# GpSimd takes the shift by the maximum for the four 512-column tiles of each attention step

### Which function is being tuned?

```python
q, k, val = (proj(Wq), proj(Wk), proj(Wv))           # b, 16 heads, 512, 16
R_hat = (1.0 + jnp.exp(vv)) / (1.0 + jnp.exp(vv - wv * R))
scores = jax.nn.relu(jnp.einsum('bhqd,bhkd->bhqk', q, k)) * R_hat[None]
causal = jnp.triu(jnp.ones((n, n), dtype=bool), k=1)
scores = jnp.where(causal[None, None], -jnp.inf, scores)
attn = jax.nn.softmax(scores / np.sqrt(hd).astype(x.dtype), axis=-1)
ctx = jnp.einsum('bhqk,bhkd->bhqd', attn, val)
```

### What was edited?

GpSimd does the shift for the four units that are one 512-column tile (`LONG`, units 0, 2, 5 and 7 of the ten), right after VectorE's maximum for them, and tells it with a semaphore of its own, `pooled`. VectorE keeps the twelve shifts of the other six units. TensorE's `turn` waits for `pooled` or `relued` by the kind of the unit, VectorE's `maximum` waits for `pooled` before it writes into a buffer that GpSimd has read, and GpSimd's copy of the values now stands between the second and the third of its shifts.

```diff
+    LONG = [u for u in range(NU) if units[u][0][1] == T - 1]
+    ALL = list(range(NU))
+    SHORT = [u for u in ALL if u not in LONG]
...
+        def upto(which, n, u):
+
+            return n * len(which) + sum(v <= u for v in which)
...
-                def step(n, s, ahead=True):
-                    if ahead:
-                        values(n + 1, 1 - s)
+                def shift(n, u):
+                    hold(pool, maxed, n * NU + (u + 1))
+                    slot_free(pool, turned, n, u)
+                    pool.sem_inc(held, 1)
+                    r = u % SLOTS
+                    nc.gpsimd.tensor_scalar(shifted[:, r, :], scaled[:, r, :], 0.0, top[:, r, 0:1], ALU.max,
+                                            ALU.subtract).then_inc(pooled, 1)
+
+                def step(n, s):
+                    for u in LONG[:2]:
+                        shift(n, u)
+                    values(n, s)
+                    for u in LONG[2:]:
+                        shift(n, u)
...
                 def maximum(n, u, g):
+                    if (u - SLOTS) % NU in LONG and (u >= SLOTS or not isinstance(n, int) or n):
+
+                        hold(dve, pooled, upto(LONG, n if u >= SLOTS else n - 1, (u - SLOTS) % NU))
                     hold(dve, scores, n * NU + (u + 1))
...
                     for u in range(NU):
                         maximum(n, u, g)
-                        if u:
+                        if u and u - 1 in SHORT:
                             shift(n, u - 1)
-                        elif prev:
+                        elif not u and prev:
                             shift(n - 1, NU - 1)
...
                 def turn(n, s, u):
-                    pe.wait_ge(relued, n * NU + (u + 1))
+                    pe.wait_ge(pooled if u in LONG else relued, upto(LONG if u in LONG else SHORT, n, u))
```

More of the change, by code:

```diff
@@ L588, in attend @@
         relued = kit.sem("relued")
+        pooled = kit.sem("pooled")
         turned = kit.sem("turned")
@@ L682, in _ @@
                                         fill=0.0, base=0, channel_multiplier=1).then_inc(future_set, 1)
-                values(0, 0)
                 step(0, 0)
-                pairs(pool, 1, STEPS - 1, step)
-                step(STEPS - 1, (STEPS - 1) % 2, ahead=False)
+                step(1, 1)
+                pairs(pool, 2, STEPS, step)
             @block_.vector
```

### What does the profiler show before the change?

The page is one execution under the profiler, slowest core; times in us unless marked ns, Lnnn a source line. Parts: engine busy times, 40 slices in busy tenths (PEclk is TensorE's granted clock), DMA queues, the critical chain, the costliest instruction groups (busy, mean ns, idle before and its releaser), DMA issues. The chain is left out here.

```text
span 1590.6 us, 36229 instructions
## 1 busy us (share of the span) xinstructions
PE 1425.0 (90%) x9827; PEld 926.3 (58%) x9847; DVE 1226.8 (77%) x4455; ACT 740.2 (47%) x1720; POOL 411.8 (26%) x447
## 2 busy tenths in 40 slices
PE   7899969999999999999999984789996499969997
PEld 4566636666666666666666652556664265636665
DVE  5877659999999999999999973678886455514444
ACT  2344425655555555555555550223333277733232
POOL 2454510000000000000000000467776200057773
PEclk9999979999999999999999995677665699989998
DMA  5855453333433343333332314976562444445552
GB/s 179 291 194 177 158 152 99 87 98 86 125 86 99 86 125 86 99 86 99 86 99 86 98 53 133 208 256 223 192 217 80 135 145 143 142 126 170 169 170 91
DMA packets 167134, 216.17 MB, mean 136 GB/s; under 512 B 22176, under 2 KB 123184, under 8 KB 167088
## 3 DMA queue, kind: packets, MB, share of 16 engines
q1 hardware_dynamic: 124496, 167.90, 35.9%
q10 hardware_dynamic: 31920, 28.06, 5.3%
q0 software_dynamic: 10672, 19.68, 4.6%
HBM read 133.17 MB, written 85.28 MB: 137 GB/s over the span
## 5 line engine op out<-in xcount | busy, mean ns | idle before, releaser
L826 ACT ACTIVATE att_prob<-att_t 128x512 f32<-128x512 f32 (+3 forms) x1024 | 401.5, 438 | 317.1 <-PE att_t L757 313.4
L695 DVE CUSTOM_DVE_ANT_0 att_scaled<-att_s,att_table 128x512 f32<-128x512 f32 (+3 forms) x1024 | 460.1, 473 | 16.4 <-PE att_s L741 16.4
L754 PE MATMUL att_t<-ident,att_shifted 128*128 128x128 f32 x2560 | 419.3, 277 | 15.8 <-DVE att_shifted L706 15.3
L706 DVE TENSOR_SCALAR att_shifted<-att_scaled,att_top 128x512 f32<-128x512 f32 (+3 forms) x1024 | 350.7, 370 | 0.0
L754 PEld LDWEIGHTS att_t<-ident,att_shifted 128*128 128x128 f32 x2560 | 297.4, 141 | 77.6 <-issue 35.1
L741 PE MATMUL att_s<-att_K,att_Q 96*128 96x512 bf16 (+3 forms) x1024 | 247.9, 304 | 14.2 <-DMA att_K<-k_d 14.2
L757 PE MATMUL att_t<-att_future,att_identb 128*128 128x128 bf16 x1024 | 224.1, 219 | 0.0
L668 POOL COPY att_V<-V_all 128x256 f32 (+1 forms) x64 | 25.7, 402 | 698.6 <-PE att_o L770 698.6
L770 PE MATMUL att_o<-att_prob,att_V 128*32 128x512 f32 (+3 forms) x2048 | 190.3, 444 | 1.3 <-ACT att_ctxT L804 1.3
L1676 POOL DMA_INDIRECT merge_routed<-done_d,slot x128 | 126.3, 986 | 196.6 <-POOLq L1463 157.9
L741 PEld LDWEIGHTS att_s<-att_K,att_Q 96*128 96x128 bf16 x1024 | 77.0, 98 | 149.3 <-issue 81.4
(11 more groups left out here) (155 smaller groups left out, 1716.6 us busy)
## 6 DMA issues: line engine op xcount, KB each, us to landing
ctx_d<-att_ctxT ACTq DMA_DIRECT2D x64, 256.0 KB, 2.0
q_d<-proj_part SPq DMA_DIRECT2D x32, 384.0 KB, 2.5
k_d<-proj_part SPq DMA_DIRECT2D x32, 384.0 KB, 2.6
att_Q<-q_d SPq DMA_DIRECT2D x64, 192.0 KB, 3.0
att_K<-k_d SPq DMA_DIRECT2D x64, 192.0 KB, 3.4
exp_rows<-region_d ACTq DMA_DIRECT2D x39, 256.0 KB, 2.8
done_d<-exp_y SPq DMA_DIRECT2D x39, 256.0 KB, 2.2
proj_x<-in_x SPq DMA_DIRECT2D x16, 512.0 KB, 4.9
```

What stands on the lines that cost most here:

```text
L695: last = nc.vector.tensor_tensor_reduce(scaled[:, r, c:c + w], s_ps[r][:, c:c + w], table[:, g, h, N - w:N], 1.0, 0.0, ALU.mult, ALU.max, ...
L706: last = nc.vector.tensor_scalar(shifted[:, r, c:c + w], scaled[:, r, c:c + w], 0.0, top[:, r, i:i + 1], ALU.max, ALU.subtract)
L754: last = nc.tensor.matmul(t_ps[u % 2][:, c:c + P], shifted[:, u % SLOTS, c:c + P], ident[:, :], start=True, stop=c not in diagonal, is_tra ...
L826: nc.scalar.activation(out, src, ACT.Exp).then_inc(exped, 1)
```

### What were the times without the change?

| what | value |
|---|---|
| median of 3 runs | 1588.75 us (1587.99 to 1595.16) |
| the profiled execution | 1592.37 us, span 1590.6 us |
| TensorE matmul busy | 1425.0 us (90%) |
| VectorE busy | 1226.8 us (77%) |
| ScalarE busy | 740.2 us (47%) |
| GpSimd busy | 411.8 us (26%) |
| attention | from about 220 to 950 us of the span |

### What did the forecast say?

VectorE was taken to set the pace before, at 11.31 us a step; after, most likely TensorE's own work at some 10.95 us, 0.36 less, 23 us in all: 1566 us, range 1550 to 1604.

### Faster or slower?

Run time went down by 1.6%.

The changed kernel takes 1561.97 us (median of 4 runs, 1556.39 to 1568.1) against 1589.97 us before (4 runs), 28.0 us less by the medians. The estimated ratio is 0.9836, 95% interval 0.981 to 0.9862; the medians alone give 0.9824. The profiled execution took 1568.1 us, span 1566.4 us.

The account below looks back on a forecast made before the run.

Parts of the forecast that it names:

- That not all of VectorE's relief is gained: In each attention step, 1.88 us comes off VectorE but only 0.23 to 0.5 us is gained, TensorE standing just behind.
- The wait in the profile: TensorE waits 0.23 us once a step for a shifted tile; taken as the least gain, 15 us over 64 steps.
- The upper bound of 0.5 us: Most gain per attention step, 32 us in all: somewhat above 0.23 us because TensorE's ends are modelled late.
- The work taken off VectorE: Four shifts of 470 ns, 1.88 us of each 11.31 us attention step, leaving VectorE 9.43 us.
- GpSimd's shift: A 512-column shift on GpSimd in the attention step was estimated at 0.65 to 0.8 us, from its 402 ns copy.
- need not be later: GpSimd's shift starts once the maximum is there, VectorE's only after the next maximum, so its result need not come later.
- The two engines holding each other up: GpSimd's shift becomes ready as VectorE starts two short shifts; VectorE loses 0.7 us each time it yields, two in four: 10.8 us.
- The forecast's way to a slower kernel: VectorE queues behind GpSimd's shift in all four places: 12.2 us a step, near 1645 us; about one chance in five.

### Why was the prediction right?

**Main cause.** VectorE set the pace of all 64 attention steps. Taking four shifts off it ended TensorE's one wait for VectorE's shifts in each step and handed the pace to TensorE, whose stream, with a small wait for ScalarE in it, needs 10.87 us a step where VectorE needed 11.31: 0.44 x 64 = 28.2 us, of 28.0 measured. That VectorE no longer sets the pace, and GpSimd doesn't either, was shown by taking work away twice more: with the four long shifts left out altogether the step was 10.87 us, and with VectorE's twelve short ones left out instead, VectorE busy only 438 of 650 us, it was again 10.87 us. Not all of the 10.87 us is TensorE's own: with ScalarE's copy of the context tile cut from 512 to 128 columns the step was 10.80 us.

**That not all of VectorE's relief is gained: right.** The forecast was that 0.23 to 0.5 us of the 1.88 us a step would be gained, as TensorE stands just behind VectorE, most likely 0.36 (1566 us). It was 0.44 (1562 us). The wait in the profile, 0.23 us, was rightly taken as the lower bound: the record of the scores before it is 0.38 us long, though in the changed kernel the next matmul starts 0.22 us after the same scores. From start to start the gap shrank from 0.61 to 0.22 us, and the transposition behind it gave the other 0.05. The upper bound of 0.5 us had no working of its own.

**The work taken off VectorE: somewhat too large.** I counted 4 x 470 ns by the mean durations. VectorE starts the next instruction before a shift's record ends, and start to start it is 0.40 us, so 1.60 us a step is removed and 9.71 are left, not 9.43. It didn't matter to the time with four shifts moved, but with two moved it did: that kernel took 1577.5 us, and 11.31 - 2 x 0.40 + 2 x 0.32 of delays by GpSimd gives 11.15 us for its step of 11.13.

**GpSimd's shift: missed threefold.** I estimated 0.65 to 0.8 us from its copy of 256 columns (402 ns). It took 2.09 us, and 2.00 with no short shift of VectorE beside it, so it is GpSimd's own cost. The step of the prediction that failed with it is that the result "need not be later". Before, VectorE's own shift of such a tile was done 1.6 us after the maximum (601.95 to 603.56 us in its timeline, with the shifts of the unit before and the maxima of the next in between); in the changed kernel GpSimd starts 0.3 us or more after the maximum (608.10 to 608.40 us) and so is done about 2.4 us or more after it. This cost nothing because TensorE makes scores four units ahead, so a unit's maximum is ready well before its transposition: in the whole run TensorE's matmuls waited 2.7 us for GpSimd's shifts and its weight loads 4.3 us, nearly all of it in the first steps. The margin is small, and that it sufficed was in part luck, as the forecast had reckoned with a shift a third as long: of the four shifts of a step the tightest is done 0.25 us before its transposition starts (607.21 and 607.46 us). At 4 x 2.09 + 0.58 = 8.9 us of 10.87 GpSimd has little time left, too. The Trainium skill, "GPSIMD Engine Reference", section "4.1 Engine selection", has operations of one input on GpSimd at roughly line rate; the 2.0 us for 512 columns here, four times VectorE's 0.47, are far from it.

**The two engines holding each other up: the mechanism was there, its place and size were not.** The prediction saw it where GpSimd's shift starts, at 0.7 us for each of perhaps two in four, 10.8 us a step for VectorE. Measured, it is where GpSimd's shift ends. A pair of VectorE's shifts under way when GpSimd starts isn't held up (0.52 us from 608.02 us on in the changed kernel, with GpSimd starting at 608.40). A 128-column shift that VectorE starts in the last 0.65 us or so of GpSimd's instruction ends 0.08 us after that instruction: in the kernel with two shifts moved a pair of short shifts took 0.84 us beside one that ended at 608.22 us, where it takes 0.52 alone. In the changed kernel the four pairs of a step take 0.79, 0.62, 0.57 and 0.84 us, which is 0.74 us more than 4 x 0.52, so VectorE needs about 9.71 + 0.74 = 10.45 us, under TensorE's 10.87. The forecast's way to a slower kernel, 12.2 us a step, needed all four at 0.7 us; even when VectorE kept all its work and GpSimd did its four shifts as well, the step was 11.46 us, 0.15 above the kernel before.

### What carries over to other kernels?

When one engine shows no idle time and the next shows little, moving work off the first gains only up to the second; find that floor by leaving the work out altogether, here 10.87 us against 11.31, before judging how dear the moved work is. An idle engine may be four times slower at the work and still be worth it, if the pipeline has enough units in flight between producer and consumer (here the tightest result came 0.25 us early) and the slow engine fits the step, here 8.9 us of 10.87. Price what is removed by start-to-start times in the timeline, and distrust the busy time of an engine that isn't the limit.

### What did the hardware show that I had not expected?

- GpSimd holds VectorE up only in the later part of its instruction. Short shifts of VectorE that started up to about 0.65 us before the end of GpSimd's 2.09 us record ended 0.08 us after it. A 512-column shift that started 1.26 us before the end, with GpSimd's instruction already under way, took 0.47 us as if alone. VectorE's maximum of a 512-column tile isn't held up at all: it takes 0.61 us start to start without GpSimd's shifts (601.27 to 601.88 us before) and beside one (609.23 to 609.84 us after, with GpSimd's under way since 608.40). The Trainium skill, "SBUF — State Buffer", section "Who interferes with whom", says that with VectorE in a 2-port mode whoever issues first holds the shared ports for the whole instruction and the other fully blocks. The wait until GpSimd's end agrees with that; the undisturbed shift in mid-instruction does not, if the record marks when the ports are taken, and no run here tells when they are.
- VectorE's busy time fell only from 10.64 to 10.28 us a step when GpSimd's four shifts were taken away, with 9.71 us of work by start-to-start times. In part the records themselves are longer (the maximum of a 512-column tile 672 ns before and 687 in that run); for the rest, where VectorE has to wait, the end of a record is no longer covered by the start of the next (a 512-column shift is recorded at 0.47 us and costs 0.40 start to start).
- A 2.0 us instruction on GpSimd grows by 0.09 us beside VectorE's shifts (1997 to 2085 ns), and its copy of 256 columns went from 402 to 582 ns.
